# Products of zeros on TensorE in the first microseconds, and new orders for the first and the last images of a four-layer image model

### Which function is being tuned?

```
x = x + attention(LN over channels(x))     # 8 heads of 16; softmax of keys and of queries over the pixels
t = t + LN(moe0(LN(t)) + LN(t))            # top 2 of 8 experts, the same two for all tokens of an image
x = x + conv3x3(LN over channels(x))       # weights are signs, times the mean size per output channel
t = t + moe1(LN(t))                        # 8 experts of 64 -> 128 -> 64; top 2 gates of each token
```

### What does the change do?

Three edits.

1. GpSimd first sets 384 columns of HB[:, 3] to zero. TensorE begins with a wait for that memset and five fp32 products of these zeros, 128×256, into a PSUM bank that nothing else uses yet (`constant_products`). Six more stand behind `set_fold`, two more between the halves of `xn_to_channels`, all for pair 0 alone; `set_warm2` makes none. The thresholds of all waits on `memsets` rise by one.
2. `FIRST` has a new order on GpSimd, TensorE, VectorE and ScalarE.
3. `LAST` has a new order on TensorE, VectorE and ScalarE.

No instruction of the image phase is added or left out, and `PLAN` is as it was. The lists of TensorE, VectorE and ScalarE in the program now stand 15 lines further down: L893 is L908.

```diff
     pe=(
-        "context+1 queries2+1 u_to_channels0 context_turned+1 attend3 centre0+2 q_to_channels0+1 context_out+1 "
...
+        "context+1 queries2+1 u_to_channels0 set_warm2+1 context_turned+1 attend3 centre0+2 q_to_channels0+1 "
...
+        "set_fold+2 set_warm0+2 residual1+1 xn_to_channels0+2 set_warm1+2 attend1+1 xn_to_channels1+2 "
...
 FIRST = dict(
...
-        "a_hidden1:2 a_vT0:0 a_z_turned:1 a_vT1:0 b_conv0:0 b_conv1:0 b_to_tokens:0 b_to_channels:0 f_start:0 "
-        "b_gates:0 a_output:2 a_vT0:1 a_z_turned:2 a_vT1:1 b_gates_turned:0 f_hidden0:0 f_hidden1:0 b_conv0:1 "
...
+        "a_hidden1:2 a_vT0:0 a_z_turned:1 a_vT1:0 b_conv0:0 b_conv1:0 b_to_tokens:0 a_output:2 a_z_turned:2 "
+        "f_start:0 b_to_channels:0 b_gates:0 a_vT0:1 f_hidden0:0 f_hidden1:0 a_vT1:1 b_gates_turned:0 f_hidden2:0 "
...
 LAST = dict(
...
-        "f_output0:6 f_hidden4:6 f_hidden5:6 b_to_channels:7 b_gates:7 f_output1:6 f_hidden6:6 f_hidden7:6 "
...
+        "f_hidden4:6 f_output7:5 f_hidden5:6 f_hidden6:6 b_to_channels:7 f_output0:6 b_gates:7 f_start:7 "
...
-        MEMSETS, EPS_SET = 14, 6
+        MEMSETS, EPS_SET = 15, 7
...
-            for tile, value in ((pow_half[:, :], -0.5),
+            for tile, value in ((HB[:, 3, 0:P + 256], 0.0), (pow_half[:, :], -0.5),
...
+            WARM = (6, 2, 0)
+
+            def constant_products(bank, count):
+
+                for _ in range(count):
+                    mm(ps[:, bank, 0:256], HB[:, 3, 0:P], HB[:, 3, P:P + 256], start=True, stop=True)
+
+            def set_warm(k):
+                return lambda p, par: constant_products(AT_BANK[1], WARM[k])
+
+            pe.wait_ge(s["memsets"], 1)
+            constant_products(AT_BANK[1], 5)
```

More of the change, by code:

```diff
@@ L121 @@
     pe=(
[L122 to L126 removed]
+        "context+1 queries2+1 u_to_channels0 set_warm2+1 context_turned+1 attend3 centre0+2 q_to_channels0+1 "
+        "context_out+1 u_to_channels1 q_to_channels1+1 centre1+2 queries3+1 u_to_channels2 residual0+1 attend0+1 "
+        "set_fold+2 set_warm0+2 residual1+1 xn_to_channels0+2 set_warm1+2 attend1+1 xn_to_channels1+2 "
+        "q_to_channels2+1 keys_values0+2 set_second-2 keys_values1+2 u_to_channels3 set_outputs+2 queries0+2 "
+        "residual2+1 queries1+2 q_to_channels3+1 attend2+1 kv_to_tokens+2 residual3+1"
     ).split(),
@@ L142 @@
     pool=(
-        "a_rstd0:0 a_rstd1:0 a_rstd0:1 b_rstd:0 a_rstd1:1 a_rstd0:2 b_rstd:1 a_rstd1:2 b_rstd:2 a_rstd0:3 "
+        "a_rstd0:0 a_rstd1:0 a_rstd0:1 b_rstd:0 a_rstd1:1 a_rstd0:2 a_rstd1:2 b_rstd:1 b_rstd:2 a_rstd0:3 "
         "a_rstd1:3 b_rstd:3"
@@ L566, in rstd2_ @@
                 return part
-            pool.wait_ge(s["memsets"], 1)
+            pool.wait_ge(s["memsets"], 2)
             pair_periods("pool", [(f"rstd1_{h}", rstd1(h)) for h in range(2)]
@@ L643, in context_out @@
                     pe.wait_ge(s["set_dve"], SET_BO)
-                    pe.wait_ge(s["memsets"], 8)
+                    pe.wait_ge(s["memsets"], 9)
                 mm(ps[:, 1, 0:2 * P], ones_r[:, :], BOR, start=True, stop=False, skip_group_check=True)
@@ L745, in set_second @@
                 mm(ps[0:E, Q_BANK[1], 0:C], B2TA[:, :], ic[0:C, C:P], start=True, stop=True).then_inc(s["set_w2"], 1)
-            pair_periods("pe", [("set_second", set_second), ("set_fold", set_fold), ("set_outputs", set_outputs)] + [(f"{name}{h}", part(h)) for h in range(2) for name, part in (
+            pair_periods("pe", [("set_second", set_second), ("set_warm0", set_warm(0)), ("set_warm1", set_warm(1)), ("set_warm2", set_warm(2)), ("set_fold", set_fold), ("set_outputs", set_outputs)] + [(f"{name}{h}", part(h)) for h in range(2) for name, part in (
                                     ("centre", centre), ("xn_to_channels", xn_to_channels),
@@ L955, in set_conv @@
                 st.wait()
-                vec.wait_ge(s["memsets"], 11)
+                vec.wait_ge(s["memsets"], 12)
                 st.done(vec.tensor_scalar(WC[:, :, 1:4, :], WCstage.rearrange("p (x y) c -> p x y c", x=3), -1.0, None,
@@ L968, in set_layer1 @@
                 vec.wait_ge(s["ld_ffn1"], LD_FFN1)
-                vec.wait_ge(s["memsets"], 9)
+                vec.wait_ge(s["memsets"], 10)
                 for h in range(2):
```

4 lines of the change are left out of this document (removed), and 62 rows, old and new, of tables (act, pe, vec).

### Where does the old version spend its time?

How to read it: one execution, slowest core, us unless ns; L and a number is a source line. 1 busy time by engine, 2 the same in 40 slices (tenths; PEclk the granted TensorE clock), 3 DMA queues, 4 the chain that set the end, 5 groups by cost and what they waited for, 6 DMA issues and landing times.

```text
span 375.2 us, 5156 instructions
## 1 busy us (share of the span) xinstructions
PE 326.9 (87%) x1663; PEld 173.9 (46%) x1663; DVE 264.8 (71%) x532; ACT 235.2 (63%) x448; POOL 93.7 (25%) x82
## 2 busy tenths in 40 slices
PE   4769999999917673998999999999999999898995
PEld 4348797878803132553344344344344344333231
DVE  2396978789451446678858969969969879858471
ACT  2534767778625441587858758759769767646461
POOL 5324374654510113114004103103103103120000
PEclk9878999999965967599999999999999999996999
DMA  6961000000000000048084084093193193292473
GB/s 152 146 194 33 1 3 2 0 3 2 2 0 0 2 1 0 0 140 320 14 338 156 11 355 135 30 376 92 31 362 106 40 373 86 52 385 61 154 304 67
DMA packets 27722, 42.46 MB, mean 113 GB/s; under 512 B 15856, under 2 KB 17648, under 8 KB 27696
## 3 DMA queue, kind: packets, MB, share of 16 engines
q1 hardware_dynamic: 27696, 42.14, 35.6%
HBM read 39.25 MB, written 2.88 MB: 112 GB/s over the span
## 4 chain that ended last, share of the span: by engine, by line
PE 46%; DVE 22%; issue 8%; SPq 7%; POOL 6%; DMA 5%; ACT 4%; POOLq 1%; ACTq 0%; DVEq 0%
PE ps L782 9%; PE ps L831 5%; POOL rstdA L543 5%; PE ps L801 4%; PE ps L707 3%; PE ps L893 3%; PE ps L663 3%; DVE varA L1184 2%; SPq L484 2%; DVE HB L1293 2%; DMA GB<-spread 2%; PE ps L694 2%; PE ps L675 2%; PE ps L816 2%; DVE XN L1189 1%
## 5 line engine op out<-in xcount | busy, mean ns | idle before, releaser
L782 PE MATMUL ps<-ET,W1B 64*128 64x512 f32 x256 | 69.1, 641 | 0.8 <-ACT HB L1503 0.8
L1293 DVE TENSOR_TENSOR HB<-HB,GB 128x1024 f32<-128x1024 f32 x44 | 53.2, 1221 | 20.0 <-DMA GB<-spread 14.0
L1503 ACT ACTIVATE HB<-ps,B1B 128x1024 f32<-128x1024 f32 x44 | 48.0, 1113 | 14.5 <-PE ps L782 11.5
L543 POOL TENSOR_TENSOR rstdA<-varA,pow_half 128x8 f32<-128x8 f32 x16 | 28.6, 1787 | 77.3 <-DVE varA L1184 77.3
L893 PE MATMUL ps<-HB,W2B 128*64 128x512 f32 x176 | 45.7, 619 | 0.0
L543 POOL TENSOR_TENSOR rstdB<-varB,pow_half 128x8 f32<-128x8 f32 x8 | 14.9, 1864 | 112.8 <-DVE varB L1226 112.8
L782 PEld LDWEIGHTS ps<-ET,W1B 64*128 64x128 f32 x256 | 21.4, 189 | 30.1 <-issue 21.0
L543 POOL TENSOR_TENSOR rstd<-var,pow_half 128x4 f32<-128x4 f32 (+1 forms) x24 | 29.1, 1217 | 22.2 <-DVE var L997 13.1
L831 PE MATMUL ps<-VP,WC 128*128 128x512 f32 x96 | 27.3, 427 | 1.4 <-ACT VP L1466 1.4
L1293 DVE TENSOR_TENSOR XC<-XC,GB 128x1024 f32<-128x1024 f32 x20 | 24.2, 1220 | 5.9 <-DMA GB<-spread 3.0
L558 POOL TENSOR_TENSOR QS<-QS,rqsum 128x512 f32<-128x512 f32 x16 | 16.9, 1058 | 31.6 <-DVE rqsum L1058 31.6
(11 more groups left out here) (222 smaller groups left out, 618.5 us busy)
## 6 DMA issues: line engine op xcount, KB each, us to landing
GB<-spread SPq DMA_DIRECT2D x64, 512.0 KB, 7.2
out<-W1stage SPq DMA_DIRECT2D x8, 256.0 KB, 2.9
XC<-in_x SPq DMA_DIRECT2D x6, 256.0 KB, 5.7
G3R<-spread_r SPq DMA_DIRECT2D x48, 16.0 KB
T<-in_x SPq DMA_DIRECT2D x1, 512.0 KB, 3.8
W1A<-in_w1a SPq DMA_DIRECT2D x1, 512.0 KB
W1B<-in_w1b SPq DMA_DIRECT2D x1, 512.0 KB
spread_r<-KV SPq DMA_DIRECT2D x8, 64.0 KB, 9.6
```

What stands on the lines that cost most here:

```text
L543: pool.tensor_tensor(out_, var, pow_half[:, 0:n], ALU.pow).then_inc(s[rstd_sem], 1)
L782: mm(ps[:, H_BANKS[n % 2][c], :], weights[half(c), :], tokens(half(c)), start=True, stop=True).then_inc(s["h"], 1)
L1293: tt(HG[b][e], HG[b][e], GB[:, e, :], ALU.mult).then_inc(s["f_hg"], 1)
L1503: av(HG[b][e], HID[n % 2], ACT.Gelu, bias=B1B[:, e:e + 1]).then_inc(s["gelu"], 1)
```

### What were the times without the change?

| | us |
|---|---|
| median of three runs | 377.45 (378.25, 377.45, 376.9) |
| the profiled execution | 377.0 |
| its span, first to last instruction | 375.2 |

### Did it help?

The kernel now needs 1.0% less time.

The change takes 372.53 us (median of four runs, 372.19 to 372.98) against 377.41 of the kernel before: a ratio of 0.9898, 95% interval 0.9852 to 0.9943. The forecast was 372.7. The profiled execution has a span of 370.8 us against 375.2. The interval reaches 0.5% to either side, more than the 0.3% that the prediction counted on.

A forecast was written before the change was run, and what follows sets the result against it. Full TensorE stretches were bound by its work and clock, the first images by chains through other engines, 31.1 to 41.3 more by VectorE. Terms 0 − 1.8 − 3.2 + 0.3 = −4.7 took 377.45 to 372.7 us; range 369.5 to 377.0.

The forecast's parts named there:

- The start, term 0: Start: zeros speed centring by 1.7 us, but VectorE's 3.16 us of slack at the weight loads swallows it; term 0.
- My +2.0: Start, upper bound: eight inner products of zeros run at the low clock, 6.6 us, less 1.46 idle and 3.16 slack.
- The first images, −1.8 at equal clock: First images: image 1's chain on VectorE loses two instructions of image 0, 0.61 and 1.14 us; bounds 0 and −3.1.
- the two instructions: First images, VectorE: b_ss:0 (0.61 us) and f_gated0:0 (1.14 us), moved behind what image 1 needs; 1.75 together.
- The fill of TensorE's idle time: First images: a_output:2 and a_z_turned:2 go into TensorE's 6.06 us of idle time before b_to_channels:0.
- The last images, −3.2 and +0.3: Last images: the low clock over 6.70 us goes, −3.2 (bound 0); handovers at the very end, +0.3 (0 to +0.7).
- the two handovers at the very end: Very end: gelu and gate multiplication behind f_hidden7:7 are level with the products over them, so two handovers may show, +0.3.
- The step that failed: Last images: f_output0:6 fills the 0.69 us pause; the remaining one resembles 1.10 us at 175.63, so the clock stays up, −3.2.
- The sum: Whole kernel: 0 − 1.8 − 3.2 + 0.3 = −4.7, from the median 377.45 to 372.7 us; chance 0.60.
- Rival (d): First images: the clock stays low beyond 159.8, with short transposes and gate products behind b_to_channels:0; 380.1 us, chance 0.06.

The follow-up runs named there:

- e6: The changed kernel with both loads of the convolution's weights issued before the image phase's loads, the second into its own buffer; 368.91 us, ratio 0.9815 to before.
- e7: The same kernel as e6 but with no zero products; 370.86 us, ratio 0.9872 to the kernel before.
- e8: The changed kernel with eight more products of zeros in TensorE's 3.7 us pause at the start; 373.29 us, ratio 0.9943 to the kernel before.
- e2: The kernel before with only the zeros of the change, in the old orders; 378.18 us, ratio 0.9996 to the kernel before.
- e1: The changed kernel without zero products (the memset stays), both new orders kept; 372.84 us, ratio 0.9868 to the kernel before.
- e5: The changed kernel itself, timed again; 371.87 us, ratio 0.9895 to the kernel before.
- e11: The changed kernel with a_output:2 and a_z_turned:2 back behind b_gates:0, a_z_copy:2 and a_sum:2 moved back likewise; 379.44 us, ratio 1.0062 to the kernel before.
- e3: The kernel before with only the new order of the first images; 373.79 us, ratio 0.9923 to the kernel before.
- e10: The kernel before with only f_output0:6 moved, from ahead of f_hidden4:6 to between b_to_channels:7 and b_gates:7; 375.13 us, ratio 0.9960.
- e9: The changed kernel with f_output0:6 put back behind b_gates:7; 373.04 us, ratio 0.9882 to the kernel before.

### Why was the prediction right, and where it was not?

**The start, term 0 (−1.7 to +2.0).** The mechanism held: VectorE waited for the two loads with whatever it had won (2.80 and 3.01 us), and centring took 2.05. e6 and e7 show it by taking the waits away: 3.0 us less, with the zeros worth 1.95 of them. The size in the change's trace was +1.0 and not 0, for a reason that my bounds did not contain: TensorE ran into a pause of 3.73 us and worked at the low clock behind it, which costs 0.8 to 0.9 where it happens. My +2.0 stood for something else, inner products of zeros at the low clock, and they ran at the full one. e8 removes that loss and ends no sooner. In the times the zeros come to nothing within some 0.5% (e2 against before, e1 against e5), so 0 was right for the kernel's time as far as it can be told.

**The first images, −1.8 at equal clock (−3.1 to 0).** Measured from b_to_tokens:0 to b_to_channels:1: 31.6 before, 29.5 with the new order alone, −2.1, of which 0.5 is given back by b_to_channels:7 (163.8 against 163.3): −1.6. The size was right, its working less so. Putting the two instructions back costs 0.9 to 1.6 in the trace and not 1.75. The fill of TensorE's idle time, for which I booked nothing of its own, is the candidate for the rest, since a_vT0:1 starts 3.4 us earlier, but e11 did not isolate it, so that is not shown. I had reckoned at equal clock. It was not equal in the parts (a_output:2 1.94 us instead of 3.68, the two hidden products 3.79 instead of 1.99), only nearly so in their sum, and that is luck.

Another 0.8 came before this part, from the first hidden product to b_to_tokens:0. TensorE's order is unchanged there; on ScalarE the work for image 2's hidden products comes sooner. e3, whose clock changes when that of before does, takes 27.7 as before did, so there the order wins nothing. Yet 27.0 to 27.1 was seen in six of the ten traces with the new order and in none of the four with the old, so that it has a part in the other executions isn't excluded.

**The last images, −3.2 and +0.3.** The low clock was gone, as forecast, and cost 2.9 (36.3 against 33.4 in the same order), so the term was 0.3 too large; the order itself costs +0.3 at equal clock behind b_to_channels:7, to the tenth, and wins 0.3 before it. The tenth is luck: of the two handovers at the very end one shows, 0.63 us, and other waits make up the total.

The step that failed is the reason for the −3.2: that the clock stays up because f_output0:6 fills the 0.69 us before b_gates:7, as a gain of that edit alone. On the kernel before the fill does it (e10, 33.6 us to the end). But it is not needed once the first images are in the new order: e9 opens the pause again, and the clock stays; e3 has both old pauses, and the clock stays. In e3 the clock changes at the same moments as in the trace of before up to 139 us, and what differs is that the pauses come 1.6 us earlier against them. That this decides is the reading that fits all these traces; no run varies it alone. From b_to_channels:1 to b_to_channels:7 TensorE is nearly full, and that part takes 163.0 to 163.9 us in every trace, so a shift in the first images reaches the tail. I had treated the terms as independent, and each of two edits removes the same 2.9 us, so it can be won only once. Nor is it there to be won in every execution: I took it from one trace, and 9 of 27 runs of the kernel before were already at 372.95 to 376.08.

**The sum**, 372.7 against 372.53, is thus right by a correct list of what would be gone, with one term whose cause was not the one I named, and in the trace with the help of +1.0 and −1.0 that cancel. Rival (d), a low clock behind 160, did not come with the change's order. It was the right thing to fear: in e11 it came, from 164 to 171.
